# A three-stage transformer block on eight cores: an earlier handover to the softmax stage, outputs of early heads in groups, and unread TensorE products in its last waits

## The edit

- Start: half of the first rows is loaded from ScalarE's queue; ScalarE waits for the two gains and shifts of the first norm alone, and has a first exponential there; the wait for all small loads comes later.
- First to second stage: the stacks of keys and queries and the values' tile (`ks`, `qs`, `v_all`) take the place of the first stage's weights `wk` and `wq`. GpSimd clears them in the last step of the first stage, and SyncE loads the keys of the first three steps for the first four heads there. The own rows are kept turned (`feat_own`), so the queries of three steps are projected early into the bank to which the last step's part is added. Head 0's query stack is copied straight from SBUF. The last step's queries are made before its keys; the first stage no longer waits for its stores to land. The small constants of the experts are loaded in step 1 of the first stage. In head 0 the raw scores go over the first half of the keys first.
- In the second stage the weights' loads and splits begin one head later; the sums over the partial outputs of 14 heads are made in three groups, all on GpSimd.
- Behind the last heads' values TensorE runs 4, 9 and 6 products of 96x128 by 96x512 whose result nobody reads (`keep_busy`).
- Third stage: the factor 0.3 goes into the weights of the experts, and twice the input into the sum from its first term on, so that two operations ahead of the last statistics go; TensorE turns the own rows there (8 transposes).

```diff
-            sp.dma_start(x_norm[:, :, :], xs[:, 0:NT, :]).then_inc(x_first_ld, 16)
+            sp.dma_start(x_norm[:, 0:NT // 2, :], xs[:, 0:NT // 2, :]).then_inc(x_first_ld[0], 16)
...
+            def load_keys(steps, cols):
+                sp.wait_ge(parts_stored, 16 * steps)
+                for h in range(KEY_SETS):
+                    sp.wait_ge(hand.k_minus, h + 1)
+                    done = hand.last_keys_ld if h == 0 and cols.start else hand.stack_ld[h]
+                    sp.dma_start(key_rows(ks, h, cols), stacked_keys(scratch, h, cols)).then_inc(done, 16)
+            for g in range(STEPS - 1):
+                if g == STEPS - 2:
+                    load_keys(g, slice(0, g * ST))
+                store_values(g)
                 sp.wait_ge(parts_ready, g + 1)
-                if g < STEPS:
-                    for i in range(PARTS):
-                        sp.dma_start(scratch["k"][:, i, :, g * ST:(g + 1) * ST], parts[0][:, i, :]).then_inc(parts_stored, 16)
-                else:
-                    sp.dma_start(scratch["q"], parts[1]).then_inc(parts_stored, 16)
+                store_keys(g)
+            load_keys(STEPS - 1, slice((STEPS - 2) * ST, (STEPS - 1) * ST))
+            sp.wait_ge(hand.q_clear, 1)
+            for j in range(PARTS):
+                sp.wait_ge(q_made, MADE[j])
+                sp.dma_start(qs[j * PARTS * KPH:(j + 1) * PARTS * KPH, 0, :], parts[1][0:KPH, j, :].rearrange(
+                    "d (o s) -> d o s", o=1).broadcast_to([KPH, PARTS, ST])).then_inc(hand.stack_ld[0], 16)
+            for j in range(PARTS):
+                sp.dma_start(scratch["q"][:, j, :, :], parts[1][:, j, :]).then_inc(hand.queries_stored, 16)
+            sp.wait_ge(k_made, MADE[-1])
...
+            def clear_stacks():
+                pool.wait_ge(rstd_ready[2], STEPS - 1)
+                pool.wait_ge(k_full, STEPS * PAIRS)
+                for h in range(KEY_SETS):
+                    pool.memset(ks[64:ROWS, h, :].bitcast(F32), TWO_MINUS_ONES).then_inc(hand.k_minus, 1)
+                pool.wait_ge(hand.k_minus, KEY_SETS)
+                pool.wait_ge(q_full, STEPS * PAIRS)
+                pool.memset(qs[64:ROWS, :, :].bitcast(F32), 0.0).then_inc(hand.q_clear, 1)
+                pool.wait_ge(hand.q_clear, 1)
+                pool.memset(v_all[:, :, :, :], 1.0).then_inc(hand.v_set, 1)
+                pool.wait_ge(hand.v_set, 1)
...
+                else:
+                    clear_stacks()
+                if g == 1:
+                    experts_constants(pool, a, ec)
...
+            v.wait_ge(own_early, 1)
+            v.tensor_scalar(qw[:, :, :], qw[:, :, :], own_step[:, STEPS - 1:STEPS], None, ALU.mult).then_inc(own_scaled, 1)
+            v.wait_ge(norm_turned[2], STEPS * DC)
+            v.tensor_copy(feat3[:, 1, :], LAST_TURN[1][:, :]).then_inc(last_taken[1], 1)
+            v.wait_ge(last_taken[0], 1)
+            v.wait_ge(last_taken[1], 1)
+            v.scalar_tensor_tensor(feat_own[:, :, :], feat3[:, :, :], own_step[:, STEPS - 1:STEPS], feat_own[:, :, :],
+                                   ALU.mult, ALU.add).then_inc(own_added, 1)
+            v.wait_ge(proj_taken, STEPS)
+            split_last(1, q_made)
+            v.wait_ge(proj_taken, STEPS + 1)
+            v.wait_ge(parts_stored, 16 * (STEPS - 1))
+            split_last(0, k_made)
             next_values(STEPS - 1)
...
+            s.dma_start(x_norm[:, NT // 2:NT, :], xs[:, NT // 2:NT, :]).then_inc(x_first_ld[1], 16)
...
-            s.wait_ge(small_ld, SMALL)
+            s.wait_ge(gain_ld, 32)
+            s.activation(first_exp[:, :], ln1g[:, :], ACT.Exp)
...
+            own_queries_early()
+            turn_last()
             own_queries()
-            next_values(STEPS - 1)
+            project(A[0][:, :], lambda c: kw[:, c, :], lambda c: feat3[:, c, :], proj_full)
...
+EARLY_GROUPS = (0, 8), (8, 12), (12, EARLY_HEADS)
+LOADED_BEHIND = 11, 13
...
-                if m == 0:
-                    pe.wait_ge(stack_ld[h], STACK_LD)
+                h, tile, half = place_of(unit)
+                quarter = 2 * half + part
+                if k % RAWS == 0:
+                    pe.wait_ge(stack_ld[h], stack_loads(h))
+                if k == RAWS // 2:
+                    pe.wait_ge(hand.last_keys_ld, 16 * 2)
                 if part == 0 and unit >= 2:
...
+            def load_outputs(i):
+                first, end = EARLY_GROUPS[i]
+                pool.wait_ge(w_split, E * 2 * FOUR)
+                for parity, stored in enumerate(av_stored):
+                    pool.wait_ge(stored, 16 * PARTIALS * len(range(parity, end, 2)))
+                rows = slice(first * KPH, end * KPH)
+                pool.dma_start(den[rows, :, :], scratch["av"][first:end, KPH:VW, :, :]
+                               .broadcast_to([end - first, KPH, PARTIALS, ST])).then_inc(early_ld, 16)
+                pool.dma_start(num[rows, :, :], scratch["av"][first:end, 0:KPH, :, :]).then_inc(early_ld, 16)
+            def add_outputs(i, split):
+                pool.wait_ge(tops_ready, split)
+                first, end = EARLY_GROUPS[i]
+                rows = slice(first * KPH, end * KPH)
+                pool.wait_ge(early_ld, 32 * (i + 1))
+                for n, sums in enumerate((den, num)):
+                    for k in range(2):
+                        pool.tensor_tensor(sums[rows, k, :], sums[rows, k, :], sums[rows, k + 2, :], ALU.add).then_inc(early_added, 1)
+                        pool.wait_ge(early_added, 6 * i + 3 * n + k + 1)
+                    pool.tensor_tensor(sums[rows, 0, :], sums[rows, 0, :], sums[rows, 1, :], ALU.add).then_inc(early_added, 1)
+                    pool.wait_ge(early_added, 6 * i + 3 * n + 3)
             for g in range(GROUPS):
                 split_tops(g)
                 if g == 0:
                     pool.wait_ge(v_set, 2)
-                    experts_constants(pool, a, ec)
+                elif g == 1:
                     load_weights(0)
-                elif g <= E:
-                    split_weights(g - 1)
-            pool.wait_ge(num_ld, 16)
-            for i in range(2):
-                pool.tensor_tensor(num[:, i, :], num[:, i, :], num[:, i + 2, :], ALU.add).then_inc(num_added, 1)
-            pool.wait_ge(num_added, 2)
-            pool.tensor_tensor(num[:, 0, :], num[:, 0, :], num[:, 1, :], ALU.add).then_inc(num_added, 1)
+                elif g < 2 + E:
+                    split_weights(g - 2)
+                if g in LOADED_BEHIND:
+                    load_outputs(LOADED_BEHIND.index(g))
+                if g - 1 in LOADED_BEHIND:
+                    add_outputs(LOADED_BEHIND.index(g - 1), g + 1)
...
+            def keep_busy(n):
+                pe.wait_ge(exp_done, H * KEY_TILES)
+                for _ in range(n):
+                    pe.matmul(S2[1][:, :], ks[0:ROWS, (H - 1) % KEY_SETS, 0:P], qs[0:ROWS, (H - 1) % KEY_SETS, :],
+                              start=True, stop=True)
             sum_last(0)
             weigh(H * QUADS - 1)
+            keep_busy(4)
             sum_last(1)
+            keep_busy(9)
             pe.wait_ge(last_ready, LATE_HEADS)
             for t in range(NT):
                 last = pe.matmul(LAST_TURNED[:, t * P:(t + 1) * P], last_out[:, t, :], ec.ident[:, :], start=True, stop=True)
             last.then_inc(last_turned, 1)
-def experts_stage(nc, scratch, ec, x3, w1, w2, out):
+            keep_busy(6)
...
+            for i in range(NT // 2):
+                s.wait_ge(own_turned, i + 1)
+                s.activation(twice[:, 2 * i:2 * i + 2, :].rearrange("p t d -> p (t d)"), H2[i][:, :], ACT.Copy, scale=2.0)\
+                 .then_inc(own_taken, 1)
...
-                    i = v.tensor_scalar(moe[:, t, :], H2[t][:, 0:D], comb[:, t, 0:1], None, ALU.mult)
+                    i = v.scalar_tensor_tensor(moe[:, t, :], H2[t][:, 0:D], comb[:, t, 0:1], twice[:, t, :],
+                                               ALU.mult, ALU.add)
...
             def statistics(t):
                 v.wait_ge(h2_taken, H2_USES - NT + t + 1)
-                step(v.scalar_tensor_tensor(res[:, t, :], moe[:, t, :], 0.3, x3[:, t, :], ALU.mult, ALU.add))
-                step(v.bn_stats(stats[:, t, :], res[:, t, :]))
+                step(v.bn_stats(stats[:, t, :], moe[:, t, :]))
                 step(v.bn_aggr(meanvar[:, t, :], stats[:, t, :]))
                 v.tensor_scalar(var_eps[:, t:t + 1], meanvar[:, t, 1:2], EPS_LN, None, ALU.add).then_inc(var_ready, 1)
```

More of the change, by code:

```diff
@@ L53, in mark, with __init__, sem, query_rows @@
         instruction.then_inc(self.sem, 1)
-def linear_attention_stage(nc, a, scratch, x3_own):
+class Handover:
+    def __init__(self, nc, ctx):
+        def sem(name):
+            return ctx.enter_context(nc.semaphore(name))
+        self.feat_own = ctx.enter_context(nc.sbuf_tensor("feat_own", [P, DC, ST], F32))
+        with (
+            nc.sbuf_tensor("ks", [P, KEY_SETS, T], BF16) as self.ks,
```

(120 more changed lines are left out.)

135 lines of the change are left out of this document (60 added, 75 removed).

## The program it belongs to

```python
# x: (2, 2048, 256); 16 heads
def attn(x):                                   # linear attention, causal
    q, k = phi(ln(x) @ Wq), phi(ln(x) @ Wk)    # phi = elu + 1
    v = ln(x) @ Wv
    S, z = cumsum(k v^T), cumsum(k)
    x = x + (q S / max(q z, 1e-6)) @ Wo
    return x + gelu(ln2(x) @ Wf1) @ Wf2
x = layernorm(x + attn(x))
def ffn(x):                                    # 16 heads of 8, then 8 experts
    q, k, v = x @ q_w + q_b, x @ k_w + k_b, x @ v_w + v_b
    ao = softmax(q[..., :8] k^T / sqrt(8)) v
    m = [ao, 0] @ o_w + o_b
    comb = top-2 of softmax(m @ router_w + router_b), normed to 1
    moe = sum_e comb_e * (gelu(m @ w1_e + b1_e) @ w2_e + b2_e)
    return x + 0.3 * moe
x = layernorm(x + ffn(x))
```

## Baseline

| what | us |
|---|---|
| median of 3 runs (lowest, highest) | 880.29 (876.86, 883.37) |
| the profiled execution, its own time | 883.12 |
| its span on the slowest core (core 5); all cores | 881.4; 871.8 to 881.4 |
| TensorE busy in the span (VectorE, ScalarE, GpSimd) | 803.1 (510.4, 356.2, 163.7) |
| first transposes of TensorE, at | 11.32 to 12.41 |
| first product of the first stage, at | 22.86 |
| second stage's granted clock, 543 to 570 | 0.50 |
| the same, 572 to 573; 576 to 584 | 1.00; 0.50 |
| the same from 590 to 760 | 1.00 |
| granted clock, 764 to 778; 782 to 785 | 0.50; 1.00 |

### Its profile

How to read it: one execution, slowest core, us unless ns; L and a number is a source line. 1 busy time by engine, 2 the same in 40 slices (tenths; PEclk the granted TensorE clock), 3 DMA queues, 4 the chain that set the end, 5 groups by cost and what they waited for, 6 DMA issues and landing times. The chain is left out here.

```text
span 881.4 us, 13447 instructions; the slowest of 8 cores (871.8 to 881.4 us)
## 1 busy us (share of the span) xinstructions
PE 803.1 (91%) x5316; PEld 569.6 (65%) x5316; DVE 510.4 (58%) x959; ACT 356.2 (40%) x604; POOL 163.7 (19%) x241
## 2 busy tenths in 40 slices
PE   0899999999999999999999873789999999799896
PEld 0688878888888888888888751112222222288796
DVE  3743555554564554565444545768888885375456
ACT  1542144512263322445122210247777778432121
POOL 2551020000020000200000103477883000100001
PEclk9999999999999999999999986579999999889999
DMA  6410001000020000010000004443331110300000
GB/s 203 105 58 15 1 3 46 1 1 1 14 67 1 1 1 2 15 41 1 1 1 1 20 12 144 27 151 103 119 134 41 42 41 12 80 1 1 0 2 24
DMA packets 20506, 33.78 MB, mean 38 GB/s; under 512 B 7884, under 2 KB 13668, under 8 KB 20092
## 3 DMA queue, kind: packets, MB, share of 16 engines
q1 hardware_dynamic: 14108, 16.42, 6.6%
q0 software_dynamic: 4672, 16.44, 6.5%
q10 hardware_dynamic: 1664, 0.07, 0.1%
HBM read 28.30 MB, written 4.57 MB: 37 GB/s over the span
## 5 line engine op out<-in xcount | busy, mean ns | idle before, releaser
L1277 DVE TENSOR_REDUCE tops<-raw 128x1 f32<-128x1024 f32 x128 | 152.0, 1219 | 43.4 <-PE raw L1374 43.2
L1356 ACT ACTIVATE pt<-shifted 128x512 f32<-128x512 f32 x242 | 132.5, 598 | 68.2 <-PE shifted L1402 67.5
L1374 PE MATMUL raw<-ks,qs 96*128 96x512 bf16 x256 | 96.3, 419 | 16.7 <-DMA ks<-k_parts 12.7
L1402 PE MATMUL shifted<-qs,ks 96*128 96x512 bf16 x242 | 94.7, 398 | 1.8 <-DMA qs<-top_rows 1.2
L1402 PEld LDWEIGHTS shifted<-qs,ks 96*128 96x128 bf16 x242 | 23.2, 99 | 99.7 <-ACT pt L1356 71.3
L841 PE MATMUL num_den<-vt,work 128*128 128x65 f32 x512 | 71.1, 262 | 0.0
L1413 PE MATMUL av<-pt,v_all 128*9 128x512 f32 x512 | 69.4, 615 | 0.1
L841 PEld LDWEIGHTS num_den<-vt,work 128*128 128x128 f32 x512 | 67.4, 192 | 0.0
L731 PE MATMUL upd<-wo,work 128*128 128x256 f32 x256 | 58.0, 379 | 0.8 <-ACT work L655 0.8
L838 PE MATMUL num_den<-state,qT 128*128 128x130 f32 x256 | 55.4, 298 | 1.1 <-ACT work L674 1.1
L392 DVE TENSOR_TENSOR work<-kq,causal 128x512 f32<-128x512 f32 x64 | 41.1, 684 | 20.9 <-PE kq L802 20.9
(11 more groups left out here) (222 smaller groups left out, 1415.0 us busy)
## 6 DMA issues: line engine op xcount, KB each, us to landing
w_in<-in_L_ffn_w POOLq DMA_DIRECT2D x16, 512.0 KB, 5.1
ks<-k_parts SPq DMA_DIRECT2D x16, 288.0 KB
x<-in_x POOLq DMA_DIRECT2D x4, 512.0 KB, 4.5
x<-in_L_attn_Wf POOLq DMA_DIRECT2D x4, 512.0 KB, 4.3
x_norm<-in_x POOLq DMA_DIRECT2D x3, 512.0 KB, 5.1
k_parts<-parts SPq DMA_DIRECT2D x12, 128.0 KB, 2.3
qs<-q_parts SPq DMA_DIRECT2D x16, 72.0 KB
kT<-in_L_attn_Wk SPq DMA_DIRECT2D x1, 1024.0 KB, 9.3
```

Of the source, the lines that this page charges most:

```text
L1277: v.tensor_reduce(tops[:, tile // NT % 2, tile % NT, half:half + 1], S1[half][:, :], axis=AX.X, op=ALU.max)\
L1356: s.activation(pt[:, r % (2 * PARTIALS), :], score_bank(r), ACT.Exp, scale=KPH ** -0.5).then_inc(exp_done, 1)
L1374: last = pe.matmul(S1[unit % 2][:, part * 512:(part + 1) * 512], qs[0:ROWS, h % KEY_SETS, tile * P:(tile + 1) * P], ks[0:ROWS, h % KEY_SET ...
L1402: pe.matmul(score_bank(r), ks[0:ROWS, h % KEY_SETS, c * P:(c + 1) * P], qs[0:ROWS, h % KEY_SETS, :], start=True, stop=True).then_inc(shift ...
```

## Expected

TensorE was taken to bound the middle of each stage; gains of 5 + 15 + 5 + 1.5 = 26.5 us where it idles or runs at half clock, less 1.5 for longer waits, gave 880.3 - 25 = 855.3, predicted 855 us, range 846 to 866.

## Timing with the edit

The edit cost 1.4% of the run time.

The changed kernel took 895.11 us (median; lowest 892.72) against 881.83 beside it: a ratio of 1.0143, 95% interval 1.0106 to 1.018. It is slower by 1.4%, where 855 was forecast. The profiled execution has a span of 890.8 us on core 5, with 810.6 us of TensorE, 503.8 of VectorE, 356.0 of ScalarE and 187.0 of GpSimd (163.7 before).

What follows compares the result with a forecast made beforehand.

Steps and rivals of the forecast that it cites:

- four places: Where TensorE stands still or runs at half clock: start 5, first to second stage 15, second to third 5, tail 1.5 us.
- the first handover: First to second stage: earlier raw scores and first turn, no wait for constants; 15 us gained.
- the forecast allowed 1.5: Whole kernel: 1.5 us taken off the summed gains for longer waits elsewhere.
- 6.5 were forecast: End of the kernel: 5 us from second to third stage and 1.5 us at the tail.
- TensorE bounds the middle of each stage, and there the change alters little: Middle of each stage: TensorE is the limit, and the change has little effect there.
- Outputs in groups end the wait for GpSimd's sums, about 1 us: Second to third stage: summing the outputs in groups removes the wait for GpSimd's sums, about 1 us gained.
- Start, 5 us: Kernel start: ScalarE, first working at 18.70, needs only the first norm's gains; about 5 us off.
- First to second stage, 15 us: Raw scores near 532.5 and first turn about 549 gain 8; GpSimd's wait for constants going gains another 7.
- Second to third stage, 5 us by the clock: TensorE kept busy: output projection 1.9 for 3.75, router 1.8 for 3.58; with transposes and routing limits, about 5 us.
- the eight turns of own rows that the forecast had booked as a cost: Second to third stage: eight transposes on TensorE, costing 1 to 1.5 us.
- Tail, 1.5 us: Kernel end: the input-adding step, 0.43 on each of four tiles, and the input's doubling go; 1.5 us gained.

## Afterwards

### Why the prediction was wrong

The forecast was 855 us, a gain of 25, summed from four places; the kernel became slower, 895.11 against 881.83 (ratio 1.0143, 1.0106 to 1.018). The gains at the start, between the first two stages and at the tail were mostly there. Two costs, most of them in the middle of the softmax stage, which the forecast had set at next to nothing, took them and more.

**The main cause: the shape of the keys' load and the outputs in groups, some 16 and 19 us.** The changed kernel stands at 894.61 us (the three runs compared). With the load of each head's keys split into three transfers of 24 rows alone, it took 878.4 and 878.9 us in two runs. With the outputs of the first 14 heads loaded and summed as in the kernel before alone, it took 875.65. With both it took 859.45 us, a ratio to the kernel before of 0.9758 (0.9733 to 0.9783). The differences are 15.9 or 16.2 for the keys and 19.0 or 19.2 for the outputs, in either order, and hold to some 2 us. All that is left of the change is thus worth some 21 us, and the two costs, some 35 together, turn it into a loss of 13.

**The profiled executions by stretch.** TensorE turns each head's row maxima once, which marks the heads. Up to the turn of the maxima of head 3 the changed kernel is 18.4 us ahead of the kernel before (604.01 to 585.64), where the start and the first handover were forecast at 20 together. From there to the turn of head 14 it loses 27.9 (128.3 to 156.2), where the forecast allowed 1.5. From there to the end it gains 0.2, where 6.5 were forecast. With the keys split and the outputs as before these are 20.7, 0.0 and 4.6.

**"TensorE bounds the middle of each stage, and there the change alters little": this step failed.** TensorE was indeed busy without a gap from 604 to 732 us, at a granted clock of 1.00, and the work there stayed the same. The diff had turned the keys' store, and with it the load from 24 rows of 3 copies into 3 copies of 24 rows, the same bytes and nearly the same issue time. In the profile the load then ran at 61 to 102 GB/s for some 3.6 us and not at 184 to 287 for 1.4 us, at one or two tenths of the DMA engines. Right behind it in SyncE's queue stands the load of the row maxima, 3 KB, for which the next shifted scores wait: TensorE's waits for it rose from 1.2 us to 20.3 us in eleven heads, and the step from head to head from 11.66 to between 12.0 and 18.7 us. The 27.9 us lost there exceed the waits, since behind the longest the granted clock fell (0.80 on average from 624.5 to 641.7). The Trainium skill states the rule ("DMA: Bandwidth & Descriptors", "Rules for kernel authors"): an outermost dimension of size c below 16, such as "a leading zero-stride broadcast of c copies", confines the transfer to at most c engines. The trace agrees, with one or two tenths of 16 engines busy, and so does the split, which brought 147 to 301 GB/s. Had the diff been read with the shapes of the transfers in mind, a cost would have been booked at this step. Issuing the maxima's rows ahead of the stacks did not help: 900.76 us, with 27.5 us of waits for the keys themselves. In both orders the slow load's length is what TensorE meets.

**"Outputs in groups end the wait for GpSimd's sums, about 1 us": wrong in sign.** It cost some 19 us. About 13 of them lie in the stage: the groups' loads, in pairs of 512, 256 and 128 KB each, run beside the heads, and with the keys split two late waits for the maxima's rows were left, 4.52 and 3.97 us, behind the first two pairs. These two heads took 18.05 and 18.27 us where the others took 11.66, the granted clock being 0.50 for some us behind each wait; with the outputs as before no such wait is left in the list and every head takes 11.66. About 4 lie at the end: from the turn of head 14 to the end of the span it is 148.9 us with the groups and 144.5 without, both with the keys split. There the last pair of loads came at 756.88 in the changed kernel, the sums took GpSimd from 764.0 to 772.0, one after the other and 1.3 us each whether on 112 rows or on 16, and the reciprocal of 3.35 us could begin only then, where before it had run beside the numerators' sums. The turn of the last outputs waited 4.1 us for it. From the second sum of the last heads to the output projection it was 7.2 us before, 11.9 in the changed kernel and 9.1 with the outputs as before. The rest of the 19 is not placed, and that the small load was slow because the DMA engines were full (six to nine tenths busy meanwhile) is read from one trace and was not tested by itself.

**Start, 5 us: the size was too large.** ScalarE began at 14.30 in place of 18.70, and the first stage's last normalisation was 2.8 us earlier (GpSimd's last root at 515.98 for 518.78). It still waited for a small load, the first norm's shift, and of the 4.4 us gained there 2.8 were left at the end of the stage.

**First to second stage, 15 us: held.** Raw scores began at 529.51, forecast 532.5. The first turn came at 544.72, forecast 549, and the wait for the constants was gone. The gain at the first shifted score, 561.91 to 548.11, was 13.8 with the start's share in it, and at the turn of head 3 it was 18.4, or 15.6 without the 2.8 of the start.

**Second to third stage, 5 us by the clock: the mechanism did not pay.** In the changed kernel the outputs were so late that the clock fell in between (granted 0.50 from 776.8 to 781.3), and the output projection took 3.53 us where 1.9 was forecast. Where the outputs came in time it did take 1.96, but leaving out the 19 products altogether changed nothing: 859.14 against 859.45. The last six are still running when the stage could change: the projection starts 1.7 us behind the last step of the outputs with them and 0.3 without. The router was halved, 3.58 to 1.95, without them as well (1.86), behind the eight turns of own rows that the forecast had booked as a cost.

**Tail, 1.5 us: held.** From the last expert's addition on the first tile to the end of the last normalisation it was 8.8 us before (870.42 to 879.22) and 7.1 in the changed kernel (881.52 to 888.62). With this and a quicker start of the experts, the stretch from their first product to the end went from 106.1 to 103.0 us, with the unread products or without them.

The range, 846 to 866, holds the kernel without the two costs, 859.45 us, and not the one that was measured. That its last 6.5 us came near, at 4.6, is luck in part, since the unread products, on which most of them were booked, brought nothing.

### What to carry to other kernels

When a diff turns a layout or the order of a broadcast, work out the leading dimension of every transfer that touches it: bytes and issue time may stay the same and the load take over twice as long, as the keys' did here. Then look at what small load stands behind it and who waits for that. Before summing work piecewise "while there is time", add up the serial steps of the last piece, since here a sum on 16 rows cost GpSimd as much as one on 112. And before filling an engine's wait to hold its clock, ask whether the filler ends before the work can go on: here it did not, and leaving it out cost nothing (859.14 us against 859.45).

### What was not expected of the hardware

- A load of 288 KB by SyncE's queue took about 1.4 us with a leading dimension of 24 and 3.6 us with one of 3.
- For a transfer of 3 KB issued right behind the slow one TensorE waited 1.07 to 2.75 us in nine of eleven heads, though the DMA engines' busy share was only 0.1 to 0.2 during the slow one.
- Beside loads that kept the DMA engines at six to nine tenths, such a transfer was issued 8.5 us before TensorE could go on.
- The issue is as cheap in the slow form as in the quick one: 0.71 us on SyncE against 0.80.
- GpSimd's two loads of the first group of outputs, 512 KB each and one of them with the denominators repeated, took 10.2 us to land (median), where 512 KB of weights took 4.8.
